# A ViT tower on one core: a new order of VectorE, ScalarE and TensorE in each attention period

### Which function is being tuned?

```python
for i in range(DEPTH):                     # 4
    y = layernorm(h, ln1_w[i], ln1_b[i])
    qkv = (y @ qkv_w[i] + qkv_b[i]).reshape(B, NTOK, 3, HEADS, hd)
    qkv = qkv.transpose(2, 0, 3, 1, 4)
    q, k, v = (qkv[0], qkv[1], qkv[2])
    attn = jax.nn.softmax(jnp.einsum('bhnd,bhmd->bhnm', q, k) * scale, axis=-1)
    o = jnp.einsum('bhnm,bhmd->bhnd', attn, v)
    o = o.transpose(0, 2, 1, 3).reshape(B, NTOK, DIM)
    h = h + (o @ proj_w[i] + proj_b[i])
    y = layernorm(h, ln2_w[i], ln2_b[i])
    y = jax.nn.gelu(y @ fc1_w[i] + fc1_b[i], approximate=False)
    h = h + (y @ fc2_w[i] + fc2_b[i])
```

### Which lines change?

The three engines' lists for a period are written out anew, one for the even and one for the odd period. No operation, shape, buffer or wait is changed; only the places are. VectorE adds the residual behind the last maximum and its split. TensorE alternates `scores` and `tscores` one by one in most places, and puts `values` 1 and 2 (even) or 0 and 1 (odd) together.

```diff
@@ VectorE, period: out_norm, residual and split_max are the old inline blocks as functions @@
-                smx(0)
-                smx(1)
-                nx3(0, "stats23")
-                nx4(1, "stats01")
-                smx(2)
-                nx3(0, "aggr")
-                smx(3)
-                if O:
...
-                smx(4)
-                smx(5)
-                nx2(0, "qlo")
-                nx2(1, "klo")
-                smx(6)
-                if O:
-                    dve.wait_ge(projected, START + n - 1)
...
-                smx(7)
-                if S:
...
-                nx(1, "V")
+                if jj == 0:
+                    smx(0)
+                    smx(1)
+                    nx3("stats23")
+                    smx(2)
+                    smx(3)
+                    out_norm()
+                    smx(4)
+                    smx(5)
+                    smx(6)
+                    smx(7)
+                    split_max()
+                    residual()
+                    nx2("qlo")
+                    nx3("aggr")
+                else:
+                    smx(0)
+                    smx(1)
+                    smx(2)
+                    smx(3)
+                    out_norm()
+                    smx(4)
+                    nx4("stats01")
+                    smx(5)
+                    nx("V")
+                    nx2("klo")
+                    smx(6)
+                    smx(7)
+                    split_max()
+                    residual()
@@ ScalarE, period: out_copy and out_turned are the old inline blocks as functions @@
-                nx(0, "yT")
-                negmax()
-                if O:
...
-                expo(0)
-                expo(1)
-                expo(2)
-                expo(3)
-                nx(0, "qhi")
-                nx(1, "khi")
-                expo(4)
-                if O:
...
-                expo(5)
-                expo(6)
-                expo(7)
+                if jj == 0:
+                    nx("yT")
+                    negmax()
+                    out_copy()
+                    expo(0)
+                    expo(1)
+                    nx("qhi")
+                    expo(2)
+                    expo(3)
+                    out_turned()
+                    expo(4)
+                    expo(5)
+                    expo(6)
+                    expo(7)
+                else:
+                    negmax()
+                    out_copy()
+                    expo(0)
+                    expo(1)
+                    expo(2)
+                    expo(3)
+                    nx("khi")
+                    expo(4)
+                    expo(5)
+                    out_turned()
+                    expo(6)
+                    expo(7)
@@ TensorE, period: values(w) is of image n-1, late_values(3) of image n-2 @@
-                scores(0)
-                nx2(0, "tr")
-                if O:
-                    values(n - 2, ob, oj, 3)
-                scores(1)
-                negmax()
-                nx2(1, "k")
-                scores(2)
-                nx2(0, "q")
-                tscores(0)
-                tscores(1)
-                scores(3)
-                to_tokens()
-                scores(4)
-                tscores(2)
-                tscores(3)
-                if T:
-                    values(si, sb_, sj, 0)
-                scores(5)
-                tscores(4)
-                to_channels()
-                tscores(5)
-                scores(6)
-                if T:
-                    values(si, sb_, sj, 1)
-                tscores(6)
-                nx(1, "v")
-                project()
-                scores(7)
-                tscores(7)
-                if T:
-                    values(si, sb_, sj, 2)
+                if jj == 0:
+                    nx2("tr")
+                    scores(0)
+                    scores(1)
+                    negmax()
+                    late_values(3)
+                    scores(2)
+                    nx2("q")
+                    tscores(0)
+                    scores(3)
+                    tscores(1)
+                    to_tokens()
+                    scores(4)
+                    tscores(2)
+                    scores(5)
+                    tscores(3)
+                    values(0)
+                    to_channels()
+                    tscores(4)
+                    scores(6)
+                    tscores(5)
+                    scores(7)
+                    project()
+                    values(1)
+                    values(2)
+                    tscores(6)
+                    tscores(7)
+                else:
+                    negmax()
+                    scores(0)
+                    scores(1)
+                    nx2("k")
+                    late_values(3)
+                    scores(2)
+                    tscores(0)
+                    tscores(1)
+                    scores(3)
+                    to_tokens()
+                    scores(4)
+                    tscores(2)
+                    nx("v")
+                    tscores(3)
+                    tscores(4)
+                    scores(5)
+                    values(0)
+                    values(1)
+                    tscores(5)
+                    scores(6)
+                    tscores(6)
+                    to_channels()
+                    scores(7)
+                    values(2)
+                    project()
+                    tscores(7)
```

More of the change, by code:

```diff
@@ L706, in smx, with nx, nx2, nx3 @@
                                          AX.X).then_inc(scores_reduced, 1)
-                def nx(j, slot):
-                    if P and j == jj:
+                def nx(slot):
+                    if P:
                         prep(gp + 1, p + 1, 1 - b, slot)
-                def nx2(j, slot):
-                    if P2 and j == jj:
+                def nx2(slot):
+                    if P2:
                         prep(gp + 2, p + 2, b, slot)
-                def nx3(j, slot):
-                    if P3 and j == jj:
+                def nx3(slot):
+                    if P3:
@@ L718, in nx3, with nx4 @@
                         prep(gp + 3, p + 3, 1 - b, slot)
-                def nx4(j, slot):
-                    if P4 and j == jj:
+                def nx4(slot):
+                    if P4:
                         prep(gp + 4, p + 4, b, slot)
-                smx(0)
-                smx(1)
-                nx3(0, "stats23")
-                nx4(1, "stats01")
-                smx(2)
-                nx3(0, "aggr")
-                smx(3)
-                if O:
[L731 to L738, removed]
@@ L761, in period, with out_norm @@
-                nx(1, "V")
+                def out_norm():
+                    if O:
+                        dve.wait_ge(out_tokens, START + n - 1)
+                        src = bank(R_BANK, TT, 512).rearrange("p (x e) -> p x e", e=32)
+                        nc.vector.reciprocal(rec[:, :], src[:, :, HD]).then_inc(out_sums_inverted, 1)
+                        dve.wait_ge(out_sums_inverted, START + n - 1)
+                        dve.wait_ge(out_normedT, START + n - 2)
+                        nc.vector.tensor_tensor(on[:, :, :].rearrange("p q (x e) -> p (q x) e", e=HD), src[:, :, 0:HD],
+                                                rec[:, :].unsqueeze(2).to_broadcast([TT, 2 * HEADS, HD]),
+                                                ALU.mult).then_inc(out_normed, 1)
@@ new lines, in residual @@
+                def residual():
+                    if O:
+                        dve.wait_ge(projected, START + n - 1)
+                        dve.wait_ge(att_bias_in, START + gp)
+                        tile0 = p * 4 + (2 * jj - 4)
+                        nc.vector.tensor_tensor(H[:, ds(tile0, 2), :], H[:, ds(tile0, 2), :],
+                                                bank(R_BANK, TT, 2 * DIM).rearrange("p (a d) -> p a d", a=2),
+                                                ALU.add).then_inc(att_added, 1)
@@ new lines, in split_max @@
+                def split_max():
+                    if S:
+                        dve.wait_ge(scores_reduced, START + 8 * n + 8)
+                        dve.wait_ge(negmaxT, START + n)
+                        high, low = M2[:, :, 96:96 + 2 * HEADS:2], M2[:, :, 97:97 + 2 * HEADS:2]
+                        nc.vector.tensor_scalar(high.bitcast(f32r), mx[:, :, :], -1.0, None, ALU.mult).then_inc(negmax_high, 1)
+                        dve.wait_ge(negmax_high, START + n + 1)
+                        nc.vector.scalar_tensor_tensor(out=low, in0=mx[:, :, :], scalar=-1.0, in1=high,
+                                                       op0=ALU.mult, op1=ALU.subtract).then_inc(negmax_split, 1)
@@ L1118, in expo @@
                                              scale=SCALE).then_inc(probs_ready, 1)
-                nx(0, "yT")
-                negmax()
-                if O:
```

(37 more changed lines are left out.)

### What does the profiler show before the change?

How to read it: one execution, slowest core, us unless ns; L and a number is a source line. 1 busy time by engine, 2 the same in 40 slices (tenths; PEclk the granted TensorE clock), 3 DMA queues, 4 the chain that set the end, 5 groups by cost and what they waited for, 6 DMA issues and landing times.

```text
span 7588.1 us, 211891 instructions
## 1 busy us (share of the span) xinstructions
PE 6817.8 (90%) x62893; PEld 5226.2 (69%) x62894; DVE 5619.5 (74%) x18268; ACT 4213.3 (56%) x8643; POOL 2498.7 (33%) x2251
## 2 busy tenths in 40 slices
PE   8999999998999999899999989999999069999654
PEld 8877777676777776677777667777767058887633
DVE  1278888787888877788888778888878878887544
ACT  0067766665776665567676657667766035554400
POOL 0022222263222225422222352222226744443622
PEclk9999999999999999999999999999999579999555
DMA  6644444303444440244444114444420000000011
GB/s 217 202 124 118 118 120 120 84 0 98 118 118 119 120 114 2 63 119 119 119 118 118 34 30 119 118 119 119 119 65 0 12 0 0 0 0 0 2 51 50
DMA packets 565778, 623.12 MB, mean 82 GB/s; under 512 B 84150, under 2 KB 515814, under 8 KB 565670
## 3 DMA queue, kind: packets, MB, share of 16 engines
q1 hardware_dynamic: 565670, 621.82, 29.2%
HBM read 400.77 MB, written 220.66 MB: 82 GB/s over the span
## 4 chain that ended last, share of the span: by engine, by line
PE 73%; DVE 8%; issue 7%; SPq 5%; ACT 4%; DVEq 1%; POOL 1%; DMA 1%; ACTq 0%; POOLq 0%
PE ps L1347 13%; PE ps L1322 11%; PE ps L1362 10%; PE ps L1469 5%; PE ps L1271 4%; DVE mx L704 4%; PE ps L1478 3%; PE ps L1395 3%; PE ps L1380 3%; PE ps L1294 3%; SPq L448 3%; PE ps L1289 2%; PE ps L1287 2%; ACT U L1173 2%; PE ps L1521 2%
## 5 line engine op out<-in xcount | busy, mean ns | idle before, releaser
L704 DVE TENSOR_REDUCE mx<-ps 99x2 f32<-99x394 f32 x4096 | 2260.2, 562 | 258.0 <-PE ps L1322 212.0
L1117 ACT ACTIVATE U<-ps 99x396 f32<-99x396 f32 x4096 | 1940.3, 500 | 719.7 <-PE ps L1347 698.8
L482 POOL TENSOR_TENSOR rstd<-ve,half 99x4 f32<-99x4 f32 x704 | 721.3, 1025 | 3796.4 <-DVE ve L675 3090.2
L1322 PE MATMUL ps<-QK 96*99 96x198 f32 x8192 | 1741.8, 295 | 59.4 <-DVE mx L704 37.0
L1322 PEld LDWEIGHTS ps<-QK 96*99 96x99 f32 x8192 | 1089.6, 167 | 671.1 <-issue 533.1
L1347 PE MATMUL ps<-QK 112*99 112x198 f32 x8192 | 1433.4, 277 | 19.4 <-ACT QK L1107 9.5
L1347 PEld LDWEIGHTS ps<-QK 112*99 112x99 f32 x8192 | 1020.7, 166 | 353.7 <-ACT U L1117 164.4
L1362 PE MATMUL ps<-U 99*32 99x198 f32 (+1 forms) x16384 | 1114.5, 344 | 0.7
L1107 ACT ACTIVATE QK<-ps 32x792 fp32r<-32x792 f32 x512 | 421.4, 823 | 422.0 <-PE ps L1335 422.0
L748 DVE TENSOR_TENSOR H<-H,ps 99x256 f32 (+1 forms) x512 | 215.7, 421 | 541.5 <-PE ps L1395 541.5
L1478 PE MATMUL ps<-w,U 128*99 128x128 f32 x4096 | 489.0, 273 | 0.0
(11 more groups left out here) (171 smaller groups left out, 11290.6 us busy)
## 6 DMA issues: line engine op xcount, KB each, us to landing
parts_d<-parts SPq DMA_DIRECT2D x256, 792.0 KB, 3.3
QK<-parts_d SPq DMA_DIRECT2D x1536, 99.0 KB, 2.3
QK<-parts_d SPq DMA_DIRECT2D x3072, 49.5 KB, 2.1
U<-in_patches SPq DMA_DIRECT2D x128, 588.0 KB, 3.7
GB<-gbe_d SPq DMA_DIRECT2D x64, 99.0 KB
out_h<-OB SPq DMA_DIRECT2D x64, 99.0 KB
out_h<-OB SPq DMA_DIRECT2D x64, 97.0 KB
out_h<-OB SPq DMA_DIRECT2D x128, 1.0 KB
```

Source lines behind the costliest of these rows:

```text
L482: nc.gpsimd.tensor_tensor(rstd[:, b, :], ve[:, b, :], half[:, :], ALU.pow).then_inc(s_pw, 1)
L704: nc.vector.reduce_max(mx[:, qt, 2 * t:2 * t + 2], bank(S_BANK + u % 2, TT, W2).rearrange("p (e m) -> p e m", e=2)[:, :, 0:VT], AX.X).then ...
L1117: nc.scalar.activation(PT[:, v % 4, :], bank(T_BANK + v % 2, TT, W2), ACT.Exp, scale=SCALE).then_inc(probs_ready, 1)
L1322: last = nc.tensor.matmul(ps[0:TT, S_BANK + u % 2, e * NT:(e + 1) * NT], QK[0:96, b, t, 0, jj * NT + qt * TT:jj * NT + (qt + 1) * TT], QK[ ...
```

### How long did it take before?

| | |
|---|---|
| time, median of 3 | 7582.57 us (7580.26 to 7588.63) |
| profiled execution | 7589.94 us, span 7588.1 us |
| busy share: PE, DVE, ACT, POOL | 90%, 74%, 56%, 33% |
| residual additions (L748) in the run | 512, two per pair |
| in 2000 to 2170 us, mean ns of one: low part of q or k (L654) | 621 |
| the same: bias of V (L684) | 692 |
| the same: negative maximum on ScalarE (L1107) | 823 |
| chain pieces, us: turn to tokens L1380, turn to channels L1388, projection L1395 | 0.44, 0.17, 0.45 |
| chain pieces, us: Q L1287, K L1289, V L1294 | 0.69, 0.69, 0.88 |
| chain piece, us: turn of the maxima L1335; records of the turn of z L1282 | 0.17; 0.50 |

### What happened to the run time?

The edit saved 4.6% of the run time.

The kernel after takes 7235.84 us (7233.86 to 7237.24), beside 7584.69 us for the kernel before in the same runs: a ratio of 0.954, 95% interval 0.9523 to 0.9557. It is 349 us faster, or 1.36 us for each of the 256 pairs of images. The forecast was 7,490 us, with a range of 7,390 to 7,600.

The account below looks back on a forecast made before the run. The prediction took TensorE's in-order work, with short waits, as the bound. New waits equalled those removed, leaving two saved switches: 0.36 us a pair, 256 x 0.36 = 92 us, so 7,490 us, range 7,390 to 7,600.

Parts of the forecast that it names:

- What bounds the kernel: Where the change acts, TensorE's in-order work: 14.7 us of a 17.06 us pair, 1.4 us of switches, about 0.95 us waiting.
- The new waits of 1.0 us a pair: Behind the even period and between odd-period maxima, VectorE's moved work adds 1.0 us of waits, as many as before.
- strongest case against: At both seams VectorE's bunched work holds TensorE 0.3 us more each; about 7,645 us; chance of slower 0.20.
- The residual: At the seam, the last maximum no longer waits for the projection; VectorE idled about 1 us ahead of each residual.
- The value blocks: In each period two value blocks stand back to back, taking away two of eight switches: 0.36 us a pair.
- One at a time, the paces of the consumers: In TensorE's list, alternating scores and transposed scores fits consumers' paces of 562 and 500 ns better; no separate gain given.

### Why the time fell by 349 us and not by 92

**The main cause.** The order of the three engines now fits so that TensorE, the bound, hardly waits: a pair of images fell from 17.11 to 15.76 us, and from 2000 to 2170 us the chain that ended last has no piece of VectorE or "issue" left. The gain needs both sides. With only VectorE's new order the kernel took 8002.59 us, with only TensorE's and ScalarE's 7743.4 us, with both 7235.84 us, and 7584.69 us before. On VectorE's side it needs two things at once. With the residual alone put back ahead of the last maximum the new kernel took 7588.02 us, 352 us more; with the preparation of later images (statistics, low parts of q and k, bias of V) alone put back in its old places it took 7616.05 us, 380 us more. ScalarE's new list was never run apart from TensorE's.

**What bounds the kernel: right.** TensorE's work of 14.7 us a pair, eight switches behind value blocks at 0.18 us each (a score block takes 0.36 us there in place of 0.18) and about 0.95 us of waits were read from the trace of before. The forecast's 14.7 comes out with 0.185 us for a score block, since the pieces are 0.18 and 0.19 in turn; with 0.18, as it was written, the sum is 14.5. The measured gain of 1.36 us a pair is 0.43 us for the value blocks and 0.93 us for the rest. With the value blocks apart again the pair takes 16.11 and 16.24 us in turn, where work and eight switches make 16.1 us, so the other edits remove nearly all the waits. The profile's busy share doesn't show them: TensorE's records cover 167.97 of the 170 us from 2000 to 2170 us before, so 0.2 us a pair look idle, and 170.00 of 170 after. The Trainium skill says in "Perfetto Trace Analysis", section "Identifying the Most-Contended Engine", that the busy share of matmuls is not a good measure of how close TensorE is to its limit. This case agrees: 99% busy, and 8% of the pair could be won.

**The new waits of 1.0 us a pair: wrong, and the step that failed.** The forecast let the new order make as many waits as it removed. An estimate of what is left: 14.7 us of work, six switches at 0.18, less 0.13 for each of the two joined value blocks is about 15.5 us, and the pair takes 15.76, so 0.25 us of waits. In the trace, 0.16 of them are at the seam between the even and the odd period, where the turn of the maxima (their transpose on TensorE) takes 0.33 us in place of 0.17. VectorE's bunched work of about 2.1 us behind the even period costs little because TensorE's new list has the projection of the output, two value blocks and two transposed score blocks behind the last score block there, and then the turn, two score blocks, K and a value block ahead of the block that needs the next first maximum. I had summed VectorE's side and priced no cover for it. The forecast also put a loss by the same bunching as its strongest case against; it did not occur. The new places of the preparation, which the forecast counted as a cost, are worth 380 us in the new kernel. In their old places an operation of the maxima's split ran beside an addition of GpSimd and took 1.16 us in place of 0.18 once a pair, which the forecast did not consider.

**The residual: half right.** It was seen that the last maximum no longer waits for the projection (idle ahead of the residual fell from 20.9 us to 1.2 us in 170 us). Missed was that this idle time is worth nothing or much depending on the other lists and on the rest of VectorE's. Moved alone in the old kernel the residual cost 37 us (7624.04 us), since the last score block itself came late. In the new one the last score block stands ahead of the projection, so the move frees a maximum that has its input. There it brings 127 us with the preparation in its old places (7743.4 to 7616.05 us) and 352 us with it in the new ones.

**The value blocks: right mechanism, too small.** The forecast took 0.18 us for each switch that goes away, 0.36 us a pair. By the pieces of the chain it is 0.30 us for each, 0.60 us a pair, as two blocks in a row take 0.81 us and not twice 0.47. With the blocks apart again the new kernel took 7345.75 us, 0.43 us a pair more; 0.16 us of the 0.60 was covered by a wait that stood there. The Trainium skill, "TensorEngine Tiling (Array Packing)", section "Key Properties", says that changing the tiling mode drains TensorE. The value blocks are the only ones with 32-column weights, and the trace agrees in that the block behind them takes 0.36 us in place of 0.18; that the tiling is the reason was not tested by itself.

**One at a time, the paces of the consumers: not separated.** Alternating scores and transposed scores was one more ground for the forecast. No run undid that alone, so its share of the 0.93 us stays open, as does that of the maxima's earlier turn in the odd period.

### What carries over to other kernels?

When several engines execute lists in order, cost the lists together: for each wait count the work that the bound engine has between the producer's input and the use, and compare it with the consumer's sum. Here one edit of one list lost 0.5% in the old order and gained 4.6% in the new one, so a part that loses alone is not yet refuted. Look also at what an engine off the bound path starts earlier or later by the new order, and what that runs beside. The upper bound of such a change is the bound engine's period less its own work, here 0.95 us of waits and the switches; start from it, and take off a new wait only where a row shows that it isn't covered.

### What did the runs show of the hardware?

- A joined pair of value blocks (16 matmuls with 32-column weights) takes 0.81 us in TensorE's chain, a single one 0.47 us, and the block behind it 0.36 in place of 0.18 us.
- With VectorE's list alone made new, TensorE was busy for 2.38 of the 3 us from 2000 to 2003 us. From 2003 to 2005 us it was busy for 1.55 us at a mean granted clock of 0.70, and from 2005 to 2007 us the granted clock was 0.50; half of full speed is the level of 1.2 GHz, and Q's product took 1.37 us in place of 0.69. This came in one pair of four, though V's bias waited 2.0 us in every pair; what sets that pair apart was not found. The kernels before and after kept a granted clock of 1.00 from 2000 to 2170 us.
- The first operation of the split (99x16, VectorE) takes 0.18 us in the kernels before and after. Where it overlaps GpSimd's addition of 99x512, it ends 0.03 us behind that addition: it took 1.16 us in the kernel with only the preparation put back, and 0.52 us with VectorE's whole old list under the new lists of the others.
